# The context's rounding moved beside the first attention, and the rounded product written anew

### What does this kernel compute?

```python
x = x + _L0_attn_ref(_layernorm(x), Wq, Wk, Wv, Wo, rms_w)    # phase A: decayed linear attention, 16 heads
x = x + _L0_xattn_ref(_layernorm(x), ctx_2048)                # phase B: product with the rounded context
...
def _L0_xattn_ref(x, weight):
    xq = quant_dequant_act_1x128(x)             # per row and block of 128: scale to 448, round to fp8, scale back
    wq = quant_dequant_weight_128x128(weight)   # per block of 128 x 128: the same
    return jnp.einsum('emk,enk->emn', xq, wq)
```

### Which lines change?

In phase A the context is rounded in 16 chunks of 128 rows, one or two in a tile of x from tile 2 on: ScalarE scales a chunk (four 128x128 blocks with a factor each), VectorE makes the powers, GpSimd adds and subtracts them, ScalarE scales back and stores the chunk to a new DRAM tensor `routing.context`. The block maxima are taken in tiles 0, 4, 7 and 10 by VectorE and GpSimd's all-reduce. The buffers are the idle parts of `w_raw`.

```diff
+c_raw, c_rows, c_magic, c_out = w_raw[:, 0:2], w_raw[:, 2], w_raw[:, 3, 0:2], w_raw[:, 3, 2:4]
...
+AMAX_AT = (0, 4, 7, 10)
+CHUNK_AT = (2, 3, 4, 5, 6, 7, 8, 9, 9, 10, 11, 12, 12, 13, 14, 15)
+def chunks_at(t):
+    return [i for i in range(NT) if CHUNK_AT[i] == t]
...
     sp.wait_ge(loaded[3], 16)
     sp.wait_ge(loaded_x[2], 16)
+    sp.wait_ge(w_lo_done, 4)
+    for b in range(2):
+        sp.dma_start(c_raw[:, b], ctx_in[b].rearrange("(c p) k -> p c k", p=P)).then_inc(loaded_c[b], 16)
     sp.wait_ge(zeros_set, 1)
     sp.wait_ge(cleared, clear_slots(sp, routing, cleared))
...
+    def scale_context(i):
+        b, n = i // EC, i % EC
+        act.wait_ge(inv_done, b + 1)
+        for c in range(EC):
+            ins = nc.scalar.activation(c_rows[:, i % 4, cols(c)], c_raw[:, b % 2, n, cols(c)], ACT.Identity, scale=c_inv[:, b % 2, EC * n + c:EC * n + c + 1])
+        ins.then_inc(scaled, 1)
+        if n == EC - 1 and b + 2 < NB:
+            act.wait_ge(scaled, i + 1)
+            act.dma_start(c_raw[:, b % 2], ctx_in[b + 2].rearrange("(c p) k -> p c k", p=P)).then_inc(loaded_c[b + 2], 16)
+    def store_context(i):
+        b, n = i // EC, i % EC
+        act.wait_ge(c_rounded, i + 1)
+        if i >= 2:
+            act.wait_ge(c_stored[i % 2], 16 * (i // 2))
+        for c in range(EC):
+            ins = nc.scalar.activation(c_out[:, i % 2, cols(c)], c_rows[:, i % 4, cols(c)], ACT.Identity, scale=c_step[:, b % 2, EC * n + c:EC * n + c + 1])
+        ins.then_inc(c_deq, 1)
+        act.wait_ge(c_deq, i + 1)
+        act.dma_start(routing.context[b, n * P:(n + 1) * P], c_out[:, i % 2]).then_inc(c_stored[i % 2], 16)
     round_weight(0)
     split_x(0)
...
             take_v(t + 1)
         if t + 2 < NT:
             split_x(t + 2)
+        for i in chunks_at(t - 1):
+            store_context(i)
+        for i in chunks_at(t + 1):
+            scale_context(i)
+    for i in chunks_at(NT - 1):
+        store_context(i)
+    for n in range(2):
+        act.wait_ge(c_stored[n], 16 * NT // 2)
...
         root(t)
         if t + 1 < NT:
             decayed_k(t + 1)
+        if t in AMAX_AT:
+            pool.wait_ge(amax_done, AMAX_AT.index(t) + 1)
+            nc.gpsimd.partition_all_reduce(c_top[:], c_amax[:], P, RED.max).then_inc(top_done, 1)
+        for i in chunks_at(t):
+            pool.wait_ge(magic_done, i + 1)
+            nc.gpsimd.tensor_tensor(c_rows[:, i % 4], c_rows[:, i % 4], c_magic[:, i % 2], ALU.add).then_inc(c_added, 1)
+            pool.wait_ge(c_added, i + 1)
+            nc.gpsimd.tensor_tensor(c_rows[:, i % 4], c_rows[:, i % 4], c_magic[:, i % 2], ALU.subtract).then_inc(c_rounded, 1)
...
+    def largest(b):
+        dve.wait_ge(loaded_c[b], 16)
+        if b > 0:
+            dve.wait_ge(top_done, b)
+        nc.vector.tensor_reduce(c_amax[:], c_raw[:, b % 2].rearrange("p n (k e) -> p (n k) e", e=P), AX.X, ALU.max, apply_absolute_value=True).then_inc(amax_done, 1)
+    def factors(b):
+        step, by = c_step[:, b % 2], c_inv[:, b % 2]
+        dve.wait_ge(top_done, b + 1)
+        if b >= 2:
+            dve.wait_ge(c_deq, EC * (b - 1))
+        steps.then_wait(nc.vector.tensor_scalar(step, c_top[:], 1e-6, None, ALU.max))
+        steps.then_wait(nc.vector.reciprocal(by, step))
+        steps.then_wait(nc.vector.tensor_scalar(by, by, FP8_MAX, None, ALU.mult))
+        nc.vector.tensor_scalar(step, step, 1.0 / FP8_MAX, None, ALU.mult).then_inc(inv_done, 1)
+    def powers(i):
+        dve.wait_ge(scaled, i + 1)
+        if i >= 2:
+            dve.wait_ge(c_rounded, i - 1)
+        m = c_magic[:, i % 2]
+        steps.then_wait(nc.vector.tensor_scalar(m.bitcast(U32), c_rows[:, i % 4].bitcast(U32), 0x7F800000, None, ALU.bitwise_and))
+        nc.vector.tensor_scalar(m, m, FP8_TINY, 1.5 * 2.0 ** 20, ALU.max, ALU.mult).then_inc(magic_done, 1)
...
         if t + 2 < NT:
             normalize(t + 2)
+        if t in AMAX_AT:
+            largest(AMAX_AT.index(t))
+        if t - 1 in AMAX_AT:
+            factors(AMAX_AT.index(t - 1))
+        for i in chunks_at(t):
+            powers(i)
         decay(t)
```

```diff
-def phase_b(core, ctx_in):
+def phase_b(core, routing):
...
+PAIRS = NT // 2
+RING = 6
+parts = (range(0, 2), range(2, 8), range(8, NT))
...
+def pair_rows(p):
+    return rows[:, p % RING].rearrange("p a e -> p (a e)")
+        if b >= 2:
+            sp.wait_ge(wt_ps, KB * (b - 1))
+        sp.dma_start(w[:, b % 2], routing.context[b].rearrange("(c p) k -> p c k", p=P)).then_inc(w_loaded[b], 16)
...
+    for p in range(PAIRS):
+        pool.wait_ge(magic_done, p + 1)
+        nc.gpsimd.tensor_tensor(pair_rows(p), pair_rows(p), magic[:, p % 2], ALU.add).then_inc(added, 1)
+        pool.wait_ge(added, p + 1)
+        nc.gpsimd.tensor_tensor(pair_rows(p), pair_rows(p), magic[:, p % 2], ALU.subtract).then_inc(rounded, 1)
+    def normalize(p):
+        if 2 * p in (0, 2, 8):
+            act.wait_ge(shift_done, 1 + (0, 2, 8).index(2 * p))
+        if p >= RING:
+            act.wait_ge(xt_ps, 2 * (p - RING) + 2)
+        for a in range(2):
+            t = 2 * p + a
+            ins = nc.scalar.activation(rows[:, p % RING, a], core.x[:, t], ACT.Identity, scale=core.rstd[:, t:t + 1], bias=shift[:, t:t + 1])
+        ins.then_inc(xn_done, 1)
+    def per_block(p, factor, done):
+        for n in range(2 * KB):
+            block = pair_rows(p)[:, n * P:(n + 1) * P]
+            ins = nc.scalar.activation(block, block, ACT.Identity, scale=factor[:, p % RING, n:n + 1])
+        ins.then_inc(done, 1)
+    def scale(p):
+        act.wait_ge(amax_done, p + 1)
+        per_block(p, inv, scaled)
+    def dequantize(p):
+        act.wait_ge(rounded, p + 1)
+        per_block(p, amax, deq_done)
...
+    for j in range(-5, PAIRS):
+        if j == -3:
+            for n in range(KB):
+                split_w(n)
+        if 0 <= j + 3 < PAIRS:
+            scale(j + 3)
+        if j + 5 < PAIRS:
+            normalize(j + 5)
+        if j == -1:
+            split_x(0)
+            split_x(1)
+        for i in (2 * j, 2 * j + 1):
+            if 0 <= i < NT - KB:
+                split_w(i + KB)
+            if 0 <= i < NT - 2:
+                split_x(i + 2)
+        if 0 <= j + 2 < PAIRS:
+            dequantize(j + 2)
...
+    def product(i):
+        b = i // TPB
+        pe.wait_ge(xt_done, i + 1)
+        pe.wait_ge(wt_done, KB * (b + 1))
+        if i >= 4:
+            pe.wait_ge(x_done, i - 3)
+        for k in range(KB):
+            last = matmul3(nc, o_bank(i)[:], xt_hi[:, i % 4, k], xt_lo[:, i % 4, k], wt_hi[:, b % 2, k], wt_lo[:, b % 2, k], start=k == 0, stop=k == KB - 1)
+        last.then_inc(o_ps, 1)
+    for n in range(KB):
+        w_transpose(n)
+    x_transpose(0)
+    x_transpose(1)
+    for i in range(NT):
+        product(i)
+        if i < NT - KB:
+            w_transpose(i + KB)
+        if i + 2 < NT:
+            x_transpose(i + 2)
...
+    def largest(p):
+        top, by = amax[:, p % RING], inv[:, p % RING]
+        dve.wait_ge(xn_done, p + 1)
+        if p >= RING:
+            dve.wait_ge(deq_done, p - RING + 1)
+        steps.then_wait(nc.vector.tensor_reduce(top, pair_rows(p).rearrange("p (n e) -> p n e", e=P), AX.X, ALU.max, apply_absolute_value=True))
+        steps.then_wait(nc.vector.tensor_scalar(top, top, 1e-4, None, ALU.max))
+        steps.then_wait(nc.vector.reciprocal(by, top))
+        steps.then_wait(nc.vector.tensor_scalar(by, by, FP8_MAX, None, ALU.mult))
+        nc.vector.tensor_scalar(top, top, 1.0 / FP8_MAX, None, ALU.mult).then_inc(amax_done, 1)
+    def powers(p):
+        dve.wait_ge(scaled, p + 1)
+        if p >= 2:
+            dve.wait_ge(rounded, p - 1)
+        m = magic[:, p % 2]
+        steps.then_wait(nc.vector.tensor_scalar(m.bitcast(U32), pair_rows(p).bitcast(U32), 0x7F800000, None, ALU.bitwise_and))
+        nc.vector.tensor_scalar(m, m, FP8_TINY, 1.5 * 2.0 ** 20, ALU.max, ALU.mult).then_inc(magic_done, 1)
...
+    def add(i):
+        dve.wait_ge(o_ps, i + 1)
+        nc.vector.tensor_tensor(core.x[:, i], core.x[:, i], o_bank(i)[:], ALU.add).then_inc(x_done, 1)
+        dve.wait_ge(x_done, i + 1)
+        nc.vector.bn_stats(core.stats[:, i, :], core.x[:, i]).then_inc(stats_done, 1)
+    for n in range(3):
+        moments(n)
+    make_shift(0)
+    for j in range(-5, PAIRS):
+        if j == -3:
+            for n in range(KB):
+                split_w(n)
+        if j == -1:
+            split_x(0)
+            split_x(1)
+        for i in (2 * j, 2 * j + 1):
+            if i > 0:
+                add(i - 1)
+            if i % 2 == 0 and 0 <= j + 4 < PAIRS:
+                largest(j + 4)
+            if i % 2 == 1 and 0 <= j + 3 < PAIRS:
+                powers(j + 3)
+            if 0 <= i < NT - KB:
+                split_w(i + KB)
+            if 0 <= i < NT - 2:
+                split_x(i + 2)
+        if j == -5:
+            make_shift(1)
+        if j == -4:
+            make_shift(2)
+    add(NT - 1)
```

(67 more changed lines are left out.)

156 lines of the change are left out of this document (60 added, 96 removed).

### Where does the old version spend its time?

One profiled execution on the slowest core, in us unless ns is written; L12 is line 12 of the kernel. 1 busy time (PEld: TensorE's weight loads), 2 busy tenths in 40 slices (PEclk: granted clock), 3 DMA queues, 4 the chain that ended last, 5 costly groups with the idle time before them and its releaser, 6 DMA issues. The chain is left out here.

```text
span 2206.3 us, 34215 instructions
## 1 busy us (share of the span) xinstructions
PE 1764.3 (80%) x11180; PEld 1468.4 (67%) x11180; DVE 1384.0 (63%) x2500; ACT 625.9 (28%) x1535; POOL 979.3 (44%) x951
## 2 busy tenths in 40 slices
PE   6999934546894999999999265665999999598895
PEld 4888833435794999999998164553766766377773
DVE  5555559977321666656665588885566665567875
ACT  2222201103111333333332111111455454443331
POOL 4454410000776999888800764401323331365540
PEclk9999966677997999999999588776788896799997
DMA  9910020000455777777643642202000000200000
GB/s 345 381 60 1 1 77 0 0 25 23 191 206 165 238 244 250 231 230 228 207 134 110 194 140 86 86 0 78 1 1 1 1 2 1 83 14 15 20 15 29
DMA packets 101370, 227.16 MB, mean 103 GB/s; under 512 B 12528, under 2 KB 17264, under 8 KB 101104
## 3 DMA queue, kind: packets, MB, share of 16 engines
q1 hardware_dynamic: 71344, 130.40, 17.0%
q0 software_dynamic: 28160, 92.30, 13.2%
q10 hardware_dynamic: 1728, 2.55, 0.3%
HBM read 129.26 MB, written 95.94 MB: 102 GB/s over the span
## 5 line engine op out<-in xcount | busy, mean ns | idle before, releaser
L1437 PE MATMUL bank<-r_up_hi,r_xt_hi 128*128 x508 | 182.4, 359 | 9.0 <-POOL r_down_lo L1373 9.0
L1439 PE MATMUL bank<-r_up_lo,r_xt_hi 128*128 x508 | 171.4, 337 | 0.0
L1438 PE MATMUL bank<-r_up_hi,r_xt_lo 128*128 x508 | 170.9, 336 | 0.0
L1623 POOL DMA_INDIRECT d_picked<-y_slots,c_slot_i x96 | 103.7, 1080 | 139.7 <-POOLq L109 112.5
L2009 ACT ACTIVATE e_prob<-bank,e_neg_top 128x128 f32<-128x128 f32 (+3 forms) x256 | 132.5, 524 | 112.9 <-DVE e_neg_top L2163 103.0
L2163 DVE TENSOR_REDUCE e_neg_top<-bank 128x2 f32<-128x256 f32 (+3 forms) x128 | 104.9, 824 | 93.7 <-PE bank L2071 93.3
L1504 DVE TENSOR_TENSOR r_ht_lo<-bank,r_ht 128x128 fp32r<-128x128 f32 x127 | 37.0, 292 | 165.1 <-ACT r_ht L1396 165.1
L2081 PE MATMUL bank<-ident,e_prob 128*128 128x128 f32 x640 | 119.6, 313 | 16.0 <-DVEq L2154 7.2
L948 POOL DMA_INDIRECT x_slots<-c_xn,c_slot_i x96 | 93.9, 978 | 81.4 <-DVE c_slot_i L1194 52.5
L1370 POOL TENSOR_TENSOR r_up_lo<-r_up_raw,r_up_hi 128x1536 fp32r<-128x1536 f32 x32 | 111.9, 3498 | 0.0
L1489 DVE TENSOR_TENSOR r_xt_lo<-bank,r_xt_hi 128x512 fp32r<-128x512 f32 x127 | 87.8, 692 | 23.3 <-ACT r_xt_hi L1384 19.5
(11 more groups left out here) (393 smaller groups left out, 5350.5 us busy)
## 6 DMA issues: line engine op xcount, KB each, us to landing
r_rows<-x_slots SPq DMA_DIRECT2D x127, 256.0 KB, 3.0
y_slots<-r_y SPq DMA_DIRECT2D x127, 256.0 KB, 2.2
x_slots<-c_zeros SPq DMA_DIRECT2D x15, 2048.0 KB, 19.2
r_up_raw<-in_wg_all_dram POOLq DMA_DIRECT2D x32, 384.0 KB, 4.1
r_up_raw<-in_wu_all_dram POOLq DMA_DIRECT2D x32, 384.0 KB, 4.9
r_down_raw<-in_wd_all_dram POOLq DMA_DIRECT2D x32, 256.0 KB, 5.1
r_down_raw<-in_wd_all_dram POOLq DMA_DIRECT2D x64, 128.0 KB, 5.7
b_w<-in_ctx_dram SPq DMA_DIRECT2D x4, 1024.0 KB, 8.9
```

The costliest lines, as they stand in the source:

```text
L1437: nc.tensor.matmul(out, xt_hi[:, u.slot(2), c], hi, start=c == 0, stop=False)
L1438: nc.tensor.matmul(out, xt_lo[:, u.slot(2), c], hi, start=False, stop=False)
L1439: last = nc.tensor.matmul(out, xt_hi[:, u.slot(2), c], up_lo[:, k, c, :].rearrange("p a n -> p (a n)"), start=False, stop=c == EC - 1)
L1623: nc.gpsimd.indirect_dma_start(out=picked[:, n % 2, k], out_offset=None, in_=routing.y_slots, in_offset=bass.IndirectOffsetOnAxis(ap=routi ...
```

### How fast was the old version?

| what | value |
|---|---|
| runs | 2190.94, 2202.97, 2209.16 us; median 2202.97 |
| profiled execution | 2208.07 us, span 2206.3 us, mean granted clock 0.869 |
| phase A | 0 to 302.5 us |
| phase B | 302.5 to 489.1 us |
| phase C starts | 489.1 us |
| busy share of the span | TensorE 80%, VectorE 63%, GpSimd 44%, ScalarE 28% |

### Did it help?

Faster: a run takes 2.7% less time than it did.

The changed kernel takes 2140.95 us, median of four runs (2129.47 to 2144.46), beside 2196.95 us of the kernel before (2182.62 to 2209.16): ratio 0.9734, interval 0.967 to 0.9798. The change is worth 56 to 77 us; the forecast was 53, or 2150 us, counted from the three runs of before that were known then (median 2202.97).

What follows compares the result with a forecast made beforehand. The prediction took phase A as TensorE-bound and phase B as one serial VectorE chain. Phase B -81.6, phase C -7.3 and phase A +36 gave -53 us, so 2150 us from 2202.97; range 2108 to 2190.

Steps and rivals of the forecast that it cites:

- Phase B, forecast 105: Rounded product: falls from 186.6 to 105 us, 81.6 less, with ScalarE slowest and VectorE right behind.
- The fill: Start of phase B: loads, context transposes, scaling and rounding come before the first product, which starts at 29 us.
- The steps: Phase B, work per pair of tiles: 10.3 us per step, ScalarE slowest at 9.8, VectorE 8.9.
- the 80 that I had named as a sign: Phase B: ScalarE busy for over 80% of it would show the forecast right.
- Phase C, forecast -7.3: Phase C: without all-reduces in phase B, GpSimd's code reload goes and the normalization starts sooner; 7.3 us gained, bounds 0 and 7.6.
- Phase A, forecast +36: First attention pays for the moved rounding: 30 for switches with lost clock, 4 ScalarE, 1.5 rest; 36 us more.
- Stalls, forecast 2.7, 5.3, 5.3 and 4.2: Phase A: GpSimd's switches to the reduce and back, 13.9 us each, in tiles 0, 4, 7, 10 stall TensorE; sum 17.5 us.
- the third rival: Phase A: a code load waits for the queues to drain; phase A +105, total 2219 us; chance 0.06.
- the first: Phase A: the code loads are cheap, both within 8.5 us; phase A loses 6 instead of 36, total 2120 us; chance 0.22.
- The term that failed is the clock: Phase A: after each of four stalls TensorE runs at half clock, 3.2 us each, 12.8 us together.
- ScalarE's term of 4 us: Phase A: ScalarE's chunk work, 3.9 us per chunk, makes tiles with three halves late; 4 us, bounds 0 and 10.
- Rival 2: Phase B sticks: VectorE's powers and small operations wait for GpSimd's additions; step 13 us, phase B 130, total 2175; chance 0.15.

Runs made afterwards that it cites:

- Experiment 7: Changed kernel with ScalarE in phase B scaling back one block of eight instead of all eight; 2124.94 us, ratio 0.9658.
- experiment 10: Changed kernel with GpSimd's two additions of phase B over only 8 of 1024 elements of a row; phase B 98.8, 2127.88 us, ratio 0.9673.
- experiment 9: Changed kernel without the bn_stats of phase B on VectorE, phase C taking the old statistics; 2124.00 us, ratio 0.9663.
- experiment 6: Changed kernel's phase A, then phase B in the order of the kernel before, taking the rounded context from DRAM; phase B 146.7, 2171.25 us, ratio 0.9895.
- experiment 12: Changed kernel plus one partition_all_reduce of a constant behind GpSimd's last addition of phase B; 2142.42 us, ratio 0.9739.
- experiment 2: Changed kernel with phase A's four partition_all_reduce replaced by a plain GpSimd copy; phase A 303.8, 2114.87 us, ratio 0.9616.
- experiment 3: Changed kernel plus two partition_all_reduce of a constant in tiles 2 and 13 of phase A; phase A 342.4, 2142.71 us, ratio 0.9749.

### Why was the prediction right, and where it was not?

**Phase B, forecast 105, measured 102.3.** The length held; its reasoning only in part, so that it held is partly luck: ScalarE was cheaper than forecast, and stalls that the forecast did not have took its place. The fill was 27.0 us to the first product (351.49 less 324.5) against 29. The steps were to be 10.3 us, bound by ScalarE, and were 9.8 on average, counted by the first context split of a step (357.82 to 406.95 for five). But a step is not ScalarE's, which was busy for 65 per cent of the phase and not for the 80 that I had named as a sign: eight scaled blocks end 2.45 us after their start, 0.30 each and not 0.40,

```profile
361.06 2.45 ACT L824 ACTIVATE b_rows<-b_rows,b_amax 128x128 f32<-128x128 f32 x8
```

so that ScalarE's step is 8.2 us of work (16 blocks 4.8, the others as forecast) and not 9.8, and it waited 20.7 us for TensorE's context transposes. Experiment 7 took 2.1 us a step from it and 2.6 us in all came out. What I had not seen stands in TensorE's timeline:

```profile
368.92 0.60 PE L884 MATMUL bank<-ident,b_rows 128*128 128x128 f32 x4
374.51 0.77 PE L71 MATMUL bank<-b_wt_hi,b_xt_hi 128*128 128x512 f32 x1 [4.99 <-issue]
```

Product 4 is the first with the second context, and waits for that context's last transpose, made right behind product 3, to be split. VectorE does this split late in its step, at 373.73 to 374.41:

```profile
373.73 0.68 DVE L946 TENSOR_TENSOR b_wt_lo<-bank,b_wt_hi 128x512 fp32r<-128x512 f32 x1
```

Products 8 and 12 wait for the same (3.35 and 1.01 us; at the last VectorE was idle, so 1 us is what the transposes and the two splits take by themselves), 9.4 us in all. From the first product on the phase holds 16 products of 2.75 us (12 matmuls, one every 0.229) and 26 groups of transposes at 0.45: 55.7 us. With these three stalls it is 65, and the product stretch is 73 long (351.5 to 424.2). Of the other 8, the half clock at the start and behind the first two stalls makes some 5, by the distance of the matmuls there (0.43 instead of 0.23), and a wait of 1.3 us for an x split before product 2 one more. The stalls stayed (9.4, 8.7 and 7.2 us) in experiments 7, 10 and 9, which fits that those gained so little. That an earlier last transpose would bring the 9 us was not tried.

**The context's part.** The forecast took the difference of two lengths and never needed the share of each. Asked for it, I subtracted VectorE's passes as if they all stood on the path, and was wrong by 23 us (experiment 6): a busy serial engine had work that lay in front of a wait.

**Phase C, forecast -7.3, measured -6.0.** L124 starts 7.1 us sooner; about 5 to 6 of them reach the rest (experiment 12 gives 4.9 back).

**Phase A, forecast +36, measured +22.0 and +24.2.** The stalls came in every tile named, and experiment 2 shows that the switches make them; two other terms were off. Stalls, forecast 2.7, 5.3, 5.3 and 4.2, sum 17.5: the k transposes of tiles 2, 6, 9 and 12 came 2.3, 5.1, 5.0 and 4.6 us later than the tile before did, sum 16.9. The two loads were 5.8 to 6.2 and 6.8 to 7.6 us long, in tile 0 and 4 beside saturated queues and in tile 7 and 10 with idle ones alike, which refutes the third rival (a load that waits for the queues) and, with the stalls there, the first. The Trainium skill (GPSIMD Engine Reference, Instruction dispatch) prices the first call into freshly loaded code at about 6 us. The first loads agree with it; the ways back are 0.8 to 1.6 us above it.

The term that failed is the clock: I charged 3.2 us for each stall, from the row where the clock stayed at half for 6.3 us after an idle of 4.04. In the tiles behind the stalls 0, 1.3, 2.7 and 1.6 us were lost, 5.6 instead of 12.8: the half clock lasted 0, 2.9, 5.7 and 3.3 us there, behind idle times of 2.15, 4.90, 4.72 and 3.77 us. Ahead of the row that I had used, TensorE had been busy for only 7.4 of 12.7 us (25.0 to 37.7 in the trace of before), while ahead of these stalls stood full tiles. But that does not explain the difference, for in experiment 3 the half clock lasted 6.1 us behind a full tile too, with the k transpose of tile 9:

```profile
207.70:213.80 6.10, 6.10 (x19) 5.14 (x20) 4.75 (x8) 1.18 (x2) 4.04 (x4) 0.51 0.19 72
```

So one row was taken for all four stalls, where the length varies from none to that of the row. What it depends on stays open.

ScalarE's term of 4 us was nearly nothing: from tile 3 to 14, outside the stalls and the tiles behind them, each k transpose kept its distance to the one before within 0.05 us, that of tile 15 came 0.6 us later, and experiment 2 left 1.3 us in all.

**Rival 2** (the shared ports) was real as a mechanism and not as a price: experiment 10. **The sum:** -84.3 -6.0 +22.0 = -68 against -53; phase A makes 14 of the 15 us, with 7 from the clock term, 4 from ScalarE's, 0.6 from the stalls and 2 from what was charged for the first and the last tile. The medians, -56 and -77, lie beyond the forecast on the same side.

### What carries over to other kernels?

A maximum over partitions on GpSimd costs two code loads, some 14 us of the engine whatever the queues do, and it costs TensorE whatever of that exceeds GpSimd's slack; where DMAs can carry 8 KB out and 1 MB back with two tiles' time to spare, it cost 5.8 us instead of 22.9, but only once the reduce behind it didn't stand in front of something urgent (17.8 before). When an engine's serial work is taken away, subtract the waits that it was hiding before promising its busy time. In a pipeline over contexts look at the changeover, the product that needs the last piece of the next operand: a wait that comes three times and is named "issue" is easily missed.

### What did the runs show of the hardware that I had not expected?

- A reduce of 2048 elements over the outer of two dimensions took 3.66 us on VectorE, where one over contiguous runs took 2.29.
- GpSimd's additions delayed VectorE's operations over 128x8 (0.17 us free, up to 1.34 and 2.21 beside an addition), while the two power passes over 128x1024, issued when GpSimd was idle, kept their 0.68 and 0.69.
- Eight scaled activations of 128x128 take 2.45 us back to back, 0.30 each, although the median one lasts 0.39. The estimate of 0.40 had the overlap of neighbours about right (0.08, here 0.09), but took 0.48 for one alone. The row that it came from, L2389, reads a bias per partition beside the scale (`f_shift`), and L824 only a scale; whether that makes the difference was not tried.
